# A block of feed-forward units moved from the first attention head to the end of the convolution stage

## The diff under test

Block 2 leaves head 0. TensorE now has its units behind the last projection of the convolution stage, ScalarE its gelus between the last projection's copy and the logarithm of the time steps, and GpSimd its `h_lo` behind those of block 1. VectorE's addition of block 1 moves from behind the fourth convolution tile to between the third and the fourth, and the addition of block 2 takes the place behind the fourth. Heads 1 to 5 keep blocks 3 to 7; head 0 has none.

```diff
@@ VectorE, convolution stage
                     if experts and m == 0:
                         add_outputs(it, 0)
+                    if experts and m == 2:
+                        add_outputs(it, 1)
                     if m > 0:
                         time_steps(m)
 
                 if experts:
-                    add_outputs(it, 1)
+                    add_outputs(it, 2)
@@ VectorE, heads
-                    if experts:
+                    if experts and h > 0:
                         add_outputs(it, 2 + h)
@@ GpSimd
                 if experts:
-                    low_halves(it, range(4, 2 * HT))
+                    low_halves(it, range(4, 3 * HT))
...
                 if experts:
-                    for h in range(AH):
-                        low_halves(it, range((2 + h) * HT, (3 + h) * HT))
+                    low_halves(it, range(3 * HT, UNITS))
@@ ScalarE, convolution stage
                 for m in range(3, CONV_TILES + G):
                     projected(m)
+                if experts:
+                    for u in range(2 * HT, 3 * HT):
+                        gelu(it, u)
+                    gate_row(it, 2)
                 act.wait_ge(S["dt_one"], at(it, "dt_one", 1))
                 s.activation(dt_tmp[:, 3], dt_tmp[:, 2], ACT.Ln).then_inc(S["dt_log"], 1)
                 silu(2)
@@ ScalarE, heads
-                    units = range((2 + h) * HT, (3 + h) * HT if experts else (2 + h) * HT)
+                    units = range((2 + h) * HT, (3 + h) * HT if experts and h > 0 else (2 + h) * HT)
...
-                    if experts:
+                    if experts and h > 0:
                         gate_row(it, 2 + h)
@@ TensorE, behind the last projection
+                if experts:
+                    for u in range(2 * HT, 3 * HT):
+                        unit(it, u)
+                    finish(it, 2)
@@ TensorE, heads
-                            pe.wait_ge(S["g_ready"], prev(it, "g_ready", 2 + h))
+                            pe.wait_ge(S["g_ready"], prev(it, "g_ready", max(2 + h, 3)))
...
-                    units = range((2 + h) * HT, (3 + h) * HT if experts else (2 + h) * HT)
+                    units = range((2 + h) * HT, (3 + h) * HT if experts and h > 0 else (2 + h) * HT)
...
-                        if experts and p == 0:
+                        if experts and p == 0 and h > 0:
                             finish(it, 2 + h)
```

## The program it belongs to

```python
x = x + conv_ssm(group_norm(x))       # in-projection, 3x3 depthwise convolution, silu, chunked scan, out-projection
t = to_tokens(x)                      # 1024 tokens, 192 channels
t = t + attention(layer_norm(t))      # 6 heads, causal
probs = softmax(layer_norm(t) @ gate_w + gate_b)          # 4 experts, the best 2 kept and normalised
h = gelu(einsum('bsd,edh->ebsh', layer_norm(t), w1) + b1) # 768 hidden units per expert
y = einsum('ebsh,ehd->ebsd', h, w2) + b2
out = t + einsum('bse,ebsd->bsd', masked_probs, y)
```

## Where the time went without the edit

| | |
|---|---|
| time, median of 3 runs (lowest to highest) | 7308.36 us (7301.77 to 7309.77) |
| profiled execution, its own time; its span | 7306.24 us; 7304.3 us |
| mean granted TensorE clock | 0.874 |
| busy: PE, DVE, ACT, POOL | 6346.2 us (87%), 4033.2 us (55%), 3342.9 us (46%), 1516.5 us (21%) |
| chain that ended last: PE, DVE, issue, ACT | 69%, 18%, 6%, 6% |
| L618, a convolution step on DVE, x512 | mean 1438 ns |
| L806, `h_lo` on POOL, x768 | mean 1394 ns |
| one block added by DVE (timeline, 949.23 to 951.75) | 2.52 us |

### Profiler output for the unedited kernel

How to read it: one execution, slowest core, us unless ns; L and a number is a source line. 1 busy time by engine, 2 the same in 40 slices (tenths; PEclk the granted TensorE clock), 3 DMA queues, 4 the chain that set the end, 5 groups by cost and what they waited for, 6 DMA issues and landing times.

```text
span 7304.3 us, 107767 instructions
## 1 busy us (share of the span) xinstructions
PE 6346.2 (87%) x34224; PEld 4380.5 (60%) x34224; DVE 4033.2 (55%) x8392; ACT 3342.9 (46%) x5542; POOL 1516.5 (21%) x1572
## 2 busy tenths in 40 slices
PE   4778989889898898988989898898988989889898
PEld 3455656656566565666656566565665656666566
DVE  6555465554745546465464655546555465554642
ACT  2334535445353444635435454353544535444364
POOL 1012122121222112221212211212212122221223
PEclk8778889798897988979889898888979889798898
DMA  1000000000000000000000000000000000000000
GB/s 51 5 8 5 12 7 3 11 8 11 5 3 11 7 11 5 5 8 7 11 5 11 7 3 11 5 11 7 3 10 8 11 5 3 11 7 11 5 5 6
DMA packets 24094, 62.01 MB, mean 8 GB/s; under 512 B 5074, under 2 KB 5908, under 8 KB 23444
## 3 DMA queue, kind: packets, MB, share of 16 engines
q1 hardware_dynamic: 23444, 53.99, 2.5%
HBM read 41.39 MB, written 12.58 MB: 7 GB/s over the span
## 4 chain that ended last, share of the span: by engine, by line
PE 69%; DVE 18%; issue 6%; ACT 6%; DMA 0%; POOL 0%; DVEq 0%; SPq 0%; ACTq 0%; POOLq 0%
PE h_ps L1047 11%; PE front_ps L1047 9%; DVE xs L618 8%; PE front_ps L1098 6%; PE front_ps L1271 6%; PE front_ps L1193 5%; PE front_ps L1255 5%; PE h_ps L1242 3%; PE front_ps L1284 3%; PE front_ps L1174 2%; PE front_ps L1211 2%; PE front_ps L1177 2%; DVE mx L713 2%; PE y_ps L1076 2%; PE y_ps L1073 1%
## 5 line engine op out<-in xcount | busy, mean ns | idle before, releaser
L806 POOL TENSOR_TENSOR h_lo<-h_raw,h_hi 128x512 fp32r<-128x512 f32 x768 | 1064.4, 1394 | 3978.4 <-ACT h_hi L889 3975.8
L1047 PE MATMUL h_ps<-ffn_in,w 128*128 128x512 f32 x3840 | 1085.9, 422 | 85.0 <-DVE mx L713 48.3
L1047 PEld LDWEIGHTS h_ps<-ffn_in,w 128*128 128x128 f32 x3840 | 762.4, 203 | 299.9 <-DVE mx L713 71.3
L888 ACT ACTIVATE h_raw<-h_ps,b 128x512 f32<-128x512 f32 x768 | 529.1, 689 | 677.5 <-PE y_ps L1077 485.8
L713 DVE TENSOR_REDUCE mx<-h_ps 128x1 f32<-128x512 f32 (+3 forms) x1152 | 589.8, 553 | 354.4 <-PE h_ps L1242 284.9
L618 DVE SCALAR_TENSOR_TENSOR xs<-x_pad,conv_w,xs 128x1024 f32<-128x1024 f32 x512 | 736.2, 1438 | 18.3
L899 ACT ACTIVATE probs<-front_ps 128x512 f32<-128x512 f32 (+3 forms) x1152 | 505.5, 489 | 508.4 <-PE front_ps L1258 359.7
L481 DVE SCALAR_TENSOR_TENSOR y_ps<-y_ps,b,gate_rows 128x512 f32<-128x512 f32 x256 | 181.4, 754 | 664.1 <-PE y_ps L1077 664.1
L889 ACT ACTIVATE h_hi<-h_ps,b 128x512 fp32r<-128x512 f32 x768 | 526.1, 685 | 0.0
L899 ACT ACTIVATE att<-front_ps 128x512 f32<-128x512 f32 x384 | 229.4, 597 | 632.2 <-PE front_ps L1193 632.2
L1271 PE MATMUL front_ps<-probs,v_tok 128*32 128x512 f32 (+3 forms) x2304 | 494.7, 507 | 0.0
(11 more groups left out here) (221 smaller groups left out, 12126.0 us busy)
## 6 DMA issues: line engine op xcount, KB each, us to landing
x_raw<-x_dram SPq DMA_DIRECT2D x16, 512.0 KB, 3.9
x_raw<-x_dram SPq DMA_DIRECT2D x32, 256.0 KB, 4.8
x_res<-x_dram SPq DMA_DIRECT2D x16, 512.0 KB, 3.8
out_dram<-acc SPq DMA_DIRECT2D x32, 256.0 KB, 2.0
x<-group_mean_dram SPq DMA_DIRECT2D x16, 256.0 KB, 2.8
x_res<-x_dram SPq DMA_DIRECT2D x16, 256.0 KB, 4.5
out_dram<-acc SPq DMA_DIRECT2D x32, 128.0 KB, 2.3
w_raw<-w_dram SPq DMA_DIRECT2D x4, 768.0 KB, 4.9
```

What stands on the lines that cost most here:

```text
L806: p.tensor_tensor(h_lo[:, u % 2, :], h_raw[:, u % 2, :], h_hi[:, u % 2, :].bitcast(F32), ALU.subtract).then_inc(S["h_lo_ready"], 1)
L888: s.activation(h_raw[:, u % 2, :], up_ps(u), ACT.Gelu, bias=b1[:, col:col + 1])
L1047: last = mm(dst, l, r, start=start and i == 0, stop=stop and i == 4)
```

## Timing with the edit

Run time went up by 0.7%.

The change made the kernel slower: 7358.52 us median (7356.38 to 7364.2) against 7309.07 us (7301.77 to 7313.48) in the same comparison, a ratio of 1.007 with a 95% interval of 1.0052 to 1.0087. The profiled execution's span is 7358.4 us at a mean granted clock of 0.874, as before.

A forecast was written before the change was run, and what follows sets the result against it. VectorE was taken to set the convolution stage's end and TensorE to limit the heads. 7.5 us lost less 8.5 saved gave -1 us a pass, -15 us in fifteen: 7293 us, range 7215 to 7365 us.

The forecast's parts named there:

- TensorE's idle time takes the block, and VectorE sets the stage: End of the convolution stage: block's matmuls move into TensorE's 15.27 us of idle time; VectorE sets that end.
- The addition ahead of the fourth tile costs 2.5 us: Convolution stage: VectorE's addition of block 1 now stands ahead of the fourth tile and costs 2.5 us.
- GpSimd slows the fourth tile by 5.5 us: Convolution stage: GpSimd's work, read as slowing the second tile by 5.5 us, would now strike the fourth too.
- Head 0 saves 8.5 us, between 4 at the slow clock and 12.5 at the full one: Head 0 without its block, from 33.25 us: saves 8.5 us, taken between 4 and 12.5 us.
- the slow case: Head 0 at the slow clock, with its waits, would need about 29 us: 4 us saved.
- the middle: Head 0 entered at the slow clock, where it may stay: 8.5 us saved, between the two clock cases.
- The full-clock case: Head 0 at the full clock: an estimated 8.5 us less still, so 12.5 us saved; 7233 us in all.
- The sum: Each pass: 7.5 us later scan against 8.5 us saved in head 0, -1 us; -15 us in fifteen.
- The rival that was named: Head 0 stays slow throughout, saves 4 us only; fifteen times 3.5 us make 7360 us; chance of slower 0.37.

## Afterwards

### Why the forecast of almost no change was wrong

The change lost 49 us (1.007 of the time before) because a pass of the loop paid 8.10 us more in its four convolution tiles (62.68 us for 54.58) and got back only 3.84 us in head 0 (29.53 us for 33.37). This holds for each of the fifteen passes with blocks. The cost had been forecast nearly in full; the gain failed to come. Runs showed two causes: GpSimd's differences for the moved block hold up VectorE (5.55 us a pass), and head 0, without its dense matmuls, runs mostly at TensorE's slow clock (useless matmuls that raised it gave 4.40 us a pass back, their own cost included). A run that took both away, by useless matmuls in head 0's waits and by a GpSimd difference of one column instead of 512, took 7257.23 us, 0.9926 of the kernel before; it leaves out nearly all of block 2's low halves, so it prices the causes and is no finished kernel.

- **TensorE's idle time takes the block, and VectorE sets the stage.** Right. TensorE's wait ahead of the scan fell from 15.27 to 5.57 us, and ScalarE still stood idle for 2.56 us ahead of the last silu, waiting for VectorE's fourth tile.
- **The addition ahead of the fourth tile costs 2.5 us.** Right for its stage. Moved alone, in the kernel before, it lengthened the tiles by 2.54 us; the total then rose by 19 us only, since about 1 us a pass came back in later stages.
- **GpSimd slows the fourth tile by 5.5 us.** Right in sum, not in place: the tile itself lost 3.63 us (14.95 for 11.32), and the two small steps ahead of it about 1 us each (1.23 us for 0.26). With GpSimd's operation cut from 512 columns to one, everything else kept, the tiles took 57.13 us, 5.55 less. These steps of VectorE have two inputs in SBUF, and GpSimd's difference reads SBUF too. The Trainium skill, page "SBUF — State Buffer", section "Who interferes with whom", names just this pair as contending, over a shared port that is locked exclusively. The trace agrees, as the second small step ended 0.11 us after GpSimd's two differences.
- **Head 0 saves 8.5 us, between 4 at the slow clock and 12.5 at the full one.** This is the step that failed: it saved 3.84 us, the slow case and not the middle. About 16.5 us of the block's matmuls left TensorE, but some 13 us came back. Three waits, for the negated maxima, the exponentials and the stacked keys, took 6.38 us where 1.1 us were, which is 5.3 us of it. The pairs of score pieces, with the matmuls that weight the values, took 16.9 us for 11.0, which is 5.9. Transposes and projection at the slow clock are 1.7 (5.57 us for 3.87). The granted clock in this head fell from 0.92 to 0.69. The full-clock case, 8.5 us less again, was an estimate that named no row.
- **The trace before had this head, and the forecast read others.** The first image runs without blocks, so its head 0 is head 0 without units, at the same place in the pass. It took 29.83 us at a clock of 0.69, which would have priced the saving at 33.37 - 29.83 = 3.5 us. The later heads of that image, from which the forecast took one of 33.1 us (clock 0.64), lie between 27.2 and 33.1 us at clocks of 0.64 to 0.81, with a gather in each. So faster heads without units did occur, but none at the full clock throughout, and head 0 was known to be entered slow (its first ten matmuls took 4.63 us, where 2.60 us was seen in the next head). The window of the first image's head 0, in the kernel before:

```profile
256.39:286.22 29.83, 23.45 (x106) 10.68 (x106) 12.96 (x29) 10.63 (x20) 0.00 (x0) 0.69 0.00 1
```

- **The slow clock is a cause and no bystander.** With 26 useless matmuls in its waits head 0 took 25.13 us, at a clock of 0.91, and the kernel fell from 7358.5 to 7308.5 us. The Trainium skill, page "TensorE: Matmul & The Clock Gate", section "What's actually happening", says that the slow level is the default and that activity lifts it. The trace agrees in direction, 0.69 without and 0.91 with the fillers; against it stands a stretch of 11.80 us in the changed head 0 that stayed at 0.50, the slow level, with TensorE busy for 11.76 us.
- **The sum.** 7.5 against 8.5 us was forecast, 8.10 against 3.84 measured, with 0.80 us gained in other stages: 3.46 us a pass and 52 us in fifteen. The two terms of the cost, 2.5 and 5.5 us, make 8.0 and not 7.5, a slip of 0.5 us. The rival that was named, head 0 slow throughout and 7360 us, came within 2 us of the 7358.5 measured. Its mechanism is the right one, though head 0 was not slow throughout (0.69 on average); that its number came so close is in part luck, as it had the cost 0.6 us too low and left out the 0.80 us gained elsewhere.

What was also learnt: ScalarE is close behind VectorE in the convolution stage. With GpSimd out of the way the tiles were 5.55 us shorter, but the scan came only 2.74 us earlier, as ScalarE's logarithm and silus now stand behind six pairs of gelus. So the new place has a second limit that shows only when the first is removed.

It stays open why the granted clock in head 0 takes the course it does. That fillers raise it is shown; how few of them would do was not tried. A kernel that computes block 2's low halves in full without GpSimd was not tried either.

### What to carry to other kernels

Before work goes into an engine's idle time, look at what the other engines do for that work: here TensorE had 15 us to spare, and VectorE, which set the end, was held 5.5 us by GpSimd's share and paid 2.5 us for the addition. What is taken out of a stage also leaves a hole: a stage that loses its dense matmuls may keep its waits and fall to the slow clock, so price it by a stretch of the same trace that runs without them, at the clock shown there, and not by the mean of two cases. The nearest stretch is the same stage in a pass that lacks the work, here head 0 of the first image. When one limit is lifted, look at once for the next one behind it.

### What was not expected of the hardware

- Useless matmuls in TensorE's waits paid for themselves: 390 more in the launch, 50 us less.
- TensorE ran 11.8 us on end at the slow level with 11.76 us of them busy, in the pairs of score pieces of head 0 of the changed kernel; in the run with useless matmuls (fillers) in its waits the second half of that head, 12.64 us, was all at the full level, as this window shows.

```profile
1139.10:1151.74 12.64, 12.20 (x89) 5.70 (x87) 7.25 (x14) 3.37 (x9) 0.00 (x0) 1.00 0.01 1
```

- GpSimd is held by VectorE as well. In the run with the difference cut to one column, that difference took 0.19 to 1.14 us beside the fourth tile. Each ended about 0.05 us after the VectorE step that was running: the two shown ended at 999.88 and 1001.19, and VectorE's steps, shown below them, at 999.82 and 1001.15.

```profile
998.74 1.14 POOL L809 TENSOR_TENSOR h_lo<-h_raw,h_hi 128x1 fp32r<-128x1 f32 x1 [1.50 <-ACT h_hi L891]
1001.00 0.19 POOL L809 TENSOR_TENSOR h_lo<-h_raw,h_hi 128x1 fp32r<-128x1 f32 x1 [1.13 <-ACT h_hi L891]
```

```profile
998.54 1.28 DVE L618 SCALAR_TENSOR_TENSOR xs<-x_pad,conv_w,xs 128x1024 f32<-128x1024 f32 x1
...
999.86 1.29 DVE L618 SCALAR_TENSOR_TENSOR xs<-x_pad,conv_w,xs 128x1024 f32<-128x1024 f32 x1
```
